# The attention values of a step issued ahead of the next step's fourth score

## What was changed

The products with the values of step st - 1 are issued ahead of the fourth score of step st, and so also ahead of the second product of that step's second unit. Where step st - 1 is one whose exponentials are masked, they stay behind both. The semaphores that each part waits for are the same.

```diff
                         pe_scores(pe, st, 2)
                         if second is not None:
                             pe_unit(pe, second, (1,))
+                        if st and st - 1 not in masks:
+                            pe_values(pe, st - 1)
                         pe_scores(pe, st, 3)
                         if second is not None:
                             pe_unit(pe, second, (0,))
-                        if st:
+                        if st - 1 in masks:
                             pe_values(pe, st - 1)
                     elif st == n_steps:
                         pe_values(pe, st - 1)
```

## The program it belongs to

```python
# causal attention, 16 heads of 8, 2048 tokens (once)
attn = jnp.einsum('bhqd,bhkd->bhqk', Q, K) * SCALE
attn = jnp.where(causal, attn, -jnp.inf)
out = jnp.einsum('bhqk,bhkd->bhqd', jax.nn.softmax(attn, axis=-1), V)
...
# attention without a mask, ahead of the experts (twice)
scores = jnp.einsum('bqhd,bkhd->bhqk', q, k) / jnp.sqrt(jnp.float32(dh))
ctx = jnp.einsum('bhqk,bkhd->bqhd', jax.nn.softmax(scores, axis=-1), v)
```

## The kernel as it stood

| | before |
|---|---|
| time, median of 3 | 2325.07 us |
| profiled execution, its own time | 2321.88 us |
| its span | 2320.2 us |
| TensorE busy | 2103.8 us (91%) |
| VectorE busy | 1812.4 us (78%) |
| ScalarE busy | 1705.0 us (73%) |
| GpSimd busy | 318.7 us (14%) |
| mean granted clock of TensorE | 0.967 |
| row maxima, L844 | 1526.0 us in 1344, 1181 ns each |
| exponentials, L899 | 1346.9 us in 2688, 592 ns each |
| values, L805 | 682.5 us in 5376 matmuls, which overlap |
| 60 to 300 us (causal) | TensorE 215.03, VectorE 178.13, ScalarE 173.81 us busy |
| 900 to 1160 us (no mask) | TensorE 253.43, VectorE 249.44, ScalarE 228.05 us busy |

### Its profile

How to read it: one execution, slowest core, us unless ns; L and a number is a source line. 1 busy time by engine, 2 the same in 40 slices (tenths; PEclk the granted TensorE clock), 3 DMA queues, 4 the chain that set the end, 5 groups by cost and what they waited for, 6 DMA issues and landing times. The chain is left out here.

```text
span 2320.2 us, 38099 instructions
## 1 busy us (share of the span) xinstructions
PE 2103.8 (91%) x14223; PEld 721.9 (31%) x14223; DVE 1812.4 (78%) x2237; ACT 1705.0 (73%) x3432; POOL 318.7 (14%) x579
## 2 busy tenths in 40 slices
PE   5899899979999999999997958799999999999886
PEld 3332222233222222222226834422222222222375
DVE  6667898728799999999933469588999999998233
ACT  4677788875888888888892523568888888888643
POOL 3211110124000000000003164410000000000122
PEclk9999999999999999999997979899999999999888
DMA  2000000000001000000011100000100000001011
GB/s 68 2 2 2 2 2 1 2 1 1 1 1 42 1 2 1 1 1 1 1 37 50 34 12 1 1 1 1 42 1 2 1 1 1 1 1 36 7 56 54
DMA packets 39203, 27.75 MB, mean 12 GB/s; under 512 B 5005, under 2 KB 35706, under 8 KB 39034
## 3 DMA queue, kind: packets, MB, share of 16 engines
q1 hardware_dynamic: 36986, 21.28, 3.2%
q0 software_dynamic: 2048, 4.20, 0.6%
HBM read 16.88 MB, written 7.86 MB: 11 GB/s over the span
## 5 line engine op out<-in xcount | busy, mean ns | idle before, releaser
L844 DVE TENSOR_REDUCE MX<-PS 128x2 f32<-128x1024 f32 (+2 forms) x1344 | 1526.0, 1181 | 152.5 <-PE PS L772 102.5
L899 ACT ACTIVATE AR<-PS 128x512 f32<-128x512 f32 (+2 forms) x2688 | 1346.9, 592 | 170.9 <-PE PS L792 169.7
L772 PE MATMUL PS<-KT,QT 64*128 64x512 bf16 (+3 forms) x2688 | 836.6, 377 | 30.8 <-DVE MX L844 25.0
L792 PE MATMUL PS<-QT,KT 64*128 64x512 bf16 (+2 forms) x2688 | 802.2, 374 | 57.5 <-ACT AR L899 13.0
L805 PE MATMUL PS<-AR,V 128*9 128x512 f32 (+3 forms) x5376 | 682.5, 579 | 5.4 <-ACT AR L899 2.7
L792 PEld LDWEIGHTS PS<-QT,KT 64*128 64x128 bf16 x2688 | 203.8, 94 | 798.7 <-ACT AR L899 632.2
L772 PEld LDWEIGHTS PS<-KT,QT 64*128 64x128 bf16 x2688 | 191.2, 93 | 257.7 <-DVE MX L844 229.5
L712 PE MATMUL PS<-AR,W2S 128*128 128x512 bf16 x576 | 140.5, 381 | 2.3 <-DVE AR L687 1.6
L805 PEld LDWEIGHTS PS<-AR,V 128*9 128x9 f32 x5376 | 80.1, 88 | 159.3 <-issue 134.6
L863 POOL CAST MP<-NM 128x16 bf16<-128x16 f32 x48 | 9.5, 197 | 769.9 <-DVE NM L851 763.1
L890 POOL TENSOR_TENSOR XH<-AR,RC 128x128 f32<-128x128 f32 x48 | 19.4, 405 | 663.0 <-PE PS L792 563.8
(11 more groups left out here) (202 smaller groups left out, 1429.3 us busy)
## 6 DMA issues: line engine op xcount, KB each, us to landing
W2S<-in_L_ffn_W_dram SPq DMA_DIRECT2D x16, 256.0 KB, 4.5
QT<-in_L_ffn_W_dram SPq DMA_DIRECT2D x2, 2048.0 KB, 8.1
AR<-slot_in_dram SPq DMA_DIRECT2D x12, 256.0 KB, 4.1
slot_out_dram<-AR SPq DMA_DIRECT2D x48, 64.0 KB, 1.5
slot_in_dram<-QT SPq DMA_DIRECT2D x1, 1536.0 KB, 7.5
QT<-AR SPq DMA_DIRECT2D x96, 6.0 KB
X<-in_L_attn_a_x_dram SPq DMA_DIRECT2D x4, 256.0 KB, 3.8
out_dram<-X SPq DMA_DIRECT2D x1, 1024.0 KB, 5.1
```

The source lines that it names most:

```text
L772: ins = pe.matmul(dst, q, k, start=True, stop=not diagonal)
L792: pe.matmul(dst[:, lo:CHUNK], k, q, start=True, stop=True).then_inc(s["filled"], 1)
L844: dve.tensor_reduce(mx_[:, i % 2, tt, 2 * pair:2 * pair + 2, part], src, AX.X, ALU.max).then_inc(s["max"], 1)
L899: act.activation(dst, bank(bank_of[n])[:, lo:CHUNK], ACT.Exp, scale=SCALE).then_inc(s["drained"], 1)
```

## A guess before measuring

VectorE's row maxima were taken to bound the unmasked steps, at 2.37 us each. To 2325 us were added 240 us for the unmasked attentions and 24 us for the masked one: 2589 us, range 2530 to 2625.

## Measured

The kernel now needs 12.8% more time.

The changed kernel took 2623.57 us (median of 4 runs, 2617.11 to 2624.97) beside 2324.93 us (2320.96 to 2325.45): a ratio of 1.1283, 95% interval 1.1261 to 1.1306. It is 299 us slower.

A forecast was written before the change was run, and what follows sets the result against it.

The forecast's parts named there:

- VectorE sets the pace before the change, and a step is 2.37 us: Unmasked steps before the change: eight row-maxima reductions take 9.48 us without a gap, 1.185 us each, so TensorE waits for VectorE.
- The second product comes at 1.31 us after a reduction ends, and VectorE is 0.5 to 0.58 us late: Second unit, unmasked steps: values between its products put VectorE's next reduction at 1.77 us, where 1.19 is wanted.
- The two attentions without a mask have 472 steps with units, 472 x 0.53 us less 10 us for gaps that VectorE already had, 240 us: Unmasked attentions, 236 steps with units each: 250 us of added VectorE idling, less some 10 for gaps already there.
- 24 us in the causal attention, 0.25 us in each of the 96 steps that get the new order: Masked attention: 64 of 160 steps keep the order; the other 96, with VectorE less full, lose 0.25 us each.
- Freed waits of the fourth score return nothing: Fourth score's wait for its buffer, 0.27 us in the trace: freeing it gains no time, since VectorE paces.
- The way to the other side: Rival: ScalarE's buffers set the step, values fill the fourth score's wait, 0.1 us in 500 steps goes: 2275 us; faster 0.03.

## Review

### Why the prediction was right on the side and the cause, and 35 us short

The prediction was 2589 us with a range of 2530 to 2625; measured were 2623.57 us beside 2324.93, 1.4 us below the upper end of the range.

The main cause is the one that was named. A unit of row maxima is two products into one of two buffers, and the change put the values, 0.98 us of TensorE, between those two products. The second product did not pass the values, so VectorE, which set the pace of 2.37 us a step with no gap, now waits for 0.68 us in each plain step. The loop of one reduction (1.22 us), the way to the first product (0.06), to the values (0.32), the values (0.98), the second product (0.39) and the way back to VectorE (0.06) is 3.03 us, and the step was measured at 3.03 us. Four runs bear it out. With both products of the unit ahead of the values the time fell from 2623.6 to 2431.4 us. With the fourth score put back ahead of the values and the unit still cut in two it did not fall, but rose to 2735.3 us, as the fourth score then ran 0.23 us behind the unit's first product and delayed the values: the step was 3.21 us. With the values moved on, ahead of the whole unit as well, it was 2438.6 us. With each reduction 0.27 us shorter, in the order of the change, the step fell by 0.27 us, once and not twice, to 2.77 us.

Point by point:

- "VectorE sets the pace before the change, and a step is 2.37 us": right. (The 249 of 260 us put down to 212 reductions are all of VectorE's passes there; the reductions alone are 248.1 us.) The Trainium skill, Perfetto Trace Analysis, section "Identifying the Most-Contended Engine", warns that matmul busy time does not tell how close TensorE is to its limit; the trace agrees, as TensorE was the busiest engine on paper (91% of the span, VectorE 78%) and yet waited for VectorE in each plain step.
- "The second product comes at 1.31 us after a reduction ends, and VectorE is 0.5 to 0.58 us late": this term was mis-sized. The trace after shows 1.36 us to the second product and 1.81 us to the next reduction, where 1.77 us had been put; and the loop holds a whole reduction of 1.22 us, where the share in a gapless row, 1.185 us, had been taken. The growth of a plain step is 0.66 us, not 0.58, and 0.53 was then used.
- "The two attentions without a mask have 472 steps with units, 472 x 0.53 us less 10 us for gaps that VectorE already had, 240 us": measured 266 us, twice 133.2 us. Both numbers were too small, and since the second is taken off, they partly cancelled. With the measured 0.66 us a step the product is 311.5 us, 61 us more than the 250 taken. The 10 us had been read from a window of 260 us, while the 472 steps at 2.37 us last some 1120 us; scaled to them, the same reading gives about 45 us as an estimate, and 311.5 less 266.4 is about 45 too. So that the total missed by only 35 us is in part luck. That the steps with gaps before the change are those that grew less was not tested by a run.
- "24 us in the causal attention, 0.25 us in each of the 96 steps that get the new order": measured 30.6 us (431.4 to 462.0 us), 0.32 us for each. No row gave the 0.25. With each reduction 0.27 us shorter this attention came down to 439.6 us, and with the unit whole to 446.2 us, so the cut unit costs there as well.
- "Freed waits of the fourth score return nothing": right for the outcome, but the reason given stopped short. Putting the values ahead of the fourth score does harm of its own. Before, the values ran while ScalarE took the fourth exponential. Ahead of the fourth score they stand in series with it: fourth score and its exponential 1.08 us, third score of the next step and the unit 0.53, values 0.98, together 2.59 us a step. With the unit whole, the kernel still took 2431.4 us, 107 us above the kernel before. With half of the fourth exponential left out in the attentions without a mask that kernel took 2337.1 us, and each such attention was back at 634.7 us (635.1 before). So 94 of the 107 us are shown to be this loop; the rest, in the causal attention, was not tested. In the change itself the loop is hidden below the one of 3.03 us: the same shorter exponential there moved 2623.6 us to no more than 2618.2.
- The way to the other side, that ScalarE's buffers set the step and 50 us would be won, did not come about: ScalarE's idle time ahead of its exponentials rose from 170 to 494 us.

The same page of the Trainium skill, section "Optimization Strategy", says that a gap that repeats on the engine that should be full can mean too few buffers. The trace shows such a gap, 0.68 us in every plain step; here the number of buffers is unchanged, and what grew is how long the filling of one takes. No third unit buffer was tried: all eight banks are taken.

### What to carry to other kernels

Before work is put somewhere in the queue of an engine that is not the bottleneck, list for each double buffer the loop from free to full to free, and add the moved work to every loop that it now stands in; the longest loop, and not the busiest engine, is the new step. A producer that fills one buffer with several instructions should get them out together, since work between them lengthens that buffer's loop by its whole time, here 0.98 us, of which 0.66 us came through in the step. Losses from two loops do not add up, so undoing the visible one shows the next: here 192 of 299 us came back, and of the 107 us that stayed at least 94 belonged to a loop that the profile of the change had hidden.

### What the runs showed of the hardware

Two products of 64 rows and 512 columns start together when they use different halves of the array's rows (1133.96 for both after the change), and 0.23 us apart when they use the same half (1103.02 and 1103.25), so moving the fourth score to the other side of the values, where it stands behind a product of the same half, cost about 0.2 us a step (3.21 us beside 3.03) and 112 us in all.

Products on different halves do not always start in the order of the program. With both products of the second unit ahead of the values, the next step's second score is issued between the two products of that step's first unit, yet both products start at 1104.36 and that score at 1104.58: the even head's product passed the odd head's score, which waited for its own half. The Trainium skill, TensorE: Matmul & The Clock Gate, section "Part 3: Packing small matmuls — row/col tiling", says that matmuls start and end in program order; the starts in this trace differ from it for products on different halves, and the measurement decides. The values did hold back what followed: they use all 128 rows, and after the change the unit's second product, of 64 rows, started only behind them, at 1133.96, although its buffer had been free since 1132.60.

A reduction of 1024 elements is recorded with 1.22 us, but in a row without gaps each one costs 1.185 us (eight in 9.48 us): a loop that holds a single one has to be summed with the longer figure. The granted clock stayed at 1.00, the 2.4 GHz level, over the whole of an attention without a mask, although TensorE was busy for 654 of 769 us there, and for 617 of 636 us before the change.
